# Mixture of experts beside attention: the second product with its operands exchanged, its result transposed back, and the loads and stores of the expert rounds reordered

### What is the reference?

```python
xn = layernorm(x)                                   # x is (4, 512, 128), float32
scores = einsum('bthr,buhr->bthu', xn @ Q, xn @ K) / sqrt(128)      # 16 heads of rank 64
attn = einsum('bthu,bud,hde->bte', softmax(scores), xn, VO)
gates = softmax(xn @ wg); expert = argmax(gates)    # 8 experts, top 1, capacity 320 tokens each
dispatched = rows of xn by expert                   # (8, 320, 128)
h = relu(dispatched @ w1 + b1)                      # w1 is (8, 128, 512)
expert_out = h @ w2 + b2                            # w2 is (8, 512, 128)
out = x + attn + gate * (expert_out at the token's slot)
```

### Which lines change?

The second product is computed with `w2` as stationary and the hidden layer as moving operand (four accumulating matmuls of 320 columns into one bank), so that its result has the output feature in the partitions. ScalarE copies it to SBUF and adds `b2` there, now one value for each partition; TensorE transposes it back in three pieces one round later, and VectorE copies these out. `w1_cur` has two buffers, `b2` is read as 8 rows and transposed together with `b1`, and `w1` of expert 1 is loaded earlier. In the SyncE queue the load of `w2` waits for the second product of the expert before, and the store of a result comes one round later. Four of ScalarE's six groups of copies for steps 22 and 23 are issued after the last round but one of its loop. The copy of the sums of step 18 is made ahead of the rounds. The transposes of the last expert's result stand behind the first two matmuls of the maxima of step 21.

```diff
         gate = sb("gate", [P, TILES])
-        w1_cur = sb("w1_cur", [D, F])
+        w1_cur = [sb(f"w1_cur{i}", [D, F]) for i in range(2)]
...
         b1_raw = eo[0][0:E * NF, 0, :]
+        b2_raw = eo[0][E * NF:E * NF + E, 0, :]
+        results = o_sb[1][:, 0:CAP]
         b1_sb = sb("b1_sb", [P, E, NF])
-        b2_sb = sb("b2_sb", [P, E, D])
+        b2_sb = sb("b2_sb", [P, E])
...
-        EOUT = [M[1], OUT[1]]
+
+        RESULT = [M[1][:, 0:CAP], OUT[1][:, 0:CAP]]
+        EOUT = OUT[0]
...
-            def load_w1(e):
-                if not (isinstance(e, int) and e == 0):
-                    sp.wait_ge(w1_ok, e)
-                sp.dma_start(w1_cur[:, :], w1_v[:, bass.ds(e, 1), :].rearrange("m o f -> m (o f)")).then_inc(w1_in, 16)
+            def load_w1(e, q):
+                if not (isinstance(e, int) and e < 2):
+                    sp.wait_ge(w1_ok, e - 1)
+                sp.dma_start(w1_cur[q][:, :], w1_v[:, bass.ds(e, 1), :].rearrange("m o f -> m (o f)")).then_inc(w1_in[q], 16)
...
                 sp.dma_start(w2_cur[q][:, :, :], w2_v[:, bass.ds(e, 1), :, :].rearrange("f o n m -> f (o n) m")).then_inc(w2_in[q], 16)
-
-            def load_b2(half):
-                e = slice(half * (E // 2), (half + 1) * (E // 2))
-                sp.dma_start(b2_sb[:, e, :], b2[e, :].rearrange("(o e) m -> o e m", o=1).to_broadcast([P, E // 2, D]))\
-                  .then_inc(bias_in, 16)
...
                     load_rows(e + 2, q)
-                    load_w1(e + 2)
-                if behind:
-                    store_rows(e - 1, 1 - q)
-                    if second:
-                        load_w2(e + 1, 1 - q)
+                    load_w1(e + 2, q)
+                if behind and second:
+                    sp.wait_ge(second_made, e)
+                    load_w2(e + 1, 1 - q)
+                if behind and not (isinstance(e, int) and e == 1):
+                    store_rows(e - 2, q)
...
                     sp.dma_start(b1_raw, b1.rearrange("e (n f) -> (e n) f", f=P)).then_inc(bias_in, 16)
-                    load_b2(0)
+                    sp.dma_start(b2_raw, b2).then_inc(bias_in, 16)
                 elif part == (2, 1):
-                    load_b2(1)
+                    load_w1(0, 0)
                 elif part == (2, 2):
-                    load_w1(0)
+                    load_w1(1, 1)
                 elif part == (2, 3):
...
-                    load_w1(1)
                     expert_io(0, 0, behind=False)
...
                     expert_io(E - 1, 1, ahead=False, second=False)
+                    store_rows(E - 2, 0)
                     store_rows(E - 1, 1)
...
             def weights_high(e, q):
-                act.wait_ge(w1_in, e * 16 + 16)
-                act.activation(w1_hi[q], w1_cur[:, :], ACT.Copy).then_inc(w1_hi_ok, 1)
+                act.wait_ge(w1_in[q], (e // 2) * 16 + 16)
+                act.activation(w1_hi[q], w1_cur[q][:, :], ACT.Copy).then_inc(w1_hi_ok, 1)
...
+            def copy_sums(s2):
+                act.wait_ge(o_made, s2.n + 1)
+                if s2.at_least(2):
+                    act.wait_ge(y_made, 2 * (s2.n - 1))
+                act.activation(o_sb[s2.par][:, :], OUT[0][:, :], ACT.Copy).then_inc(o_ok, 1)
+
             def beside(quad, k):
...
                 ahead(quad, k)
-                if s2.real() and not (ends and s2.n == HEADS - 1):
-                    act.wait_ge(o_made, s2.n + 1)
-                    if s2.at_least(2):
-                        act.wait_ge(y_made, 2 * (s2.n - 1))
-                    act.activation(o_sb[s2.par][:, :], OUT[0][:, :], ACT.Copy).then_inc(o_ok, 1)
+                copied = isinstance(quad, int) and (quad, k) == (EXPERTS_AT, 0)
+                if s2.real() and not (ends and s2.n == HEADS - 1) and not copied:
+                    copy_sums(s2)
                 if ends and s2.n == HEADS - 2:
...
                     weights_high(1, 1)
+                    copy_sums(Step(EXPERTS_AT, -2))
+
+                    def take_result(e, q):
+                        act.wait_ge(second_made, e + 1)
+                        if not (isinstance(e, int) and e == 0):
+                            act.wait_ge(eo_made, e)
+                        act.activation(results, RESULT[q], ACT.Identity, bias=b2_sb[:, bass.ds(e, 1)]).then_inc(result_ok, 1)
+
                     queries, keys = Step(EXPERTS_AT, 2), Step(EXPERTS_AT, 3)
...
-                    def two_experts_high(i):
+                    def beside_round(e, q, back=True, ahead=True):
+
+                        if back:
+                            take_result(e - 1, 1 - q)
+                        if ahead:
+                            act.wait_ge(hid_made, (e + 1) * NF)
+                            weights_high(e + 2, q)
+                            rows_high(e + 2, q)
+
+                    act.wait_ge(bias_ok, 1)
+                    beside_round(0, 0, back=False)
+                    beside_round(1, 1)
+                    with act.Fori(1, E // 2 - 1) as i:
                         for q in range(2):
-                            act.wait_ge(hid_made, (i * 2 + q - 1) * NF)
-                            weights_high(i * 2 + q, q)
-                            rows_high(i * 2 + q, q)
-
-                    two_experts_high(1)
+                            beside_round(i * 2 + q, q)
+                    beside_round(E - 2, 0, ahead=False)
                     lay_out_last(((k_hl[keys.slot], (hi_made[1], lo_made[1]), 1, k_hl_in[keys.slot]),
...
                                   (k_1h[keys.slot], (None, hi_made[1]), 1, k_1h_in[keys.slot])))
-                    with act.Fori(2, E // 2) as i:
-                        two_experts_high(i)
+                    take_result(E - 2, 0)
+                    take_result(E - 1, 1)
+                    act.wait_ge(eo_made, E)
...
                     link(dve.tensor_copy(b1_sb[:, :, :].rearrange("p e n -> p (e n)"), M[0][:, CAP:CAP + E * NF]))
-                    dve.wait_ge(bias_in, 48)
+                    dve.tensor_copy(b2_sb[:, :], M[0][:, CAP + E * NF:CAP + E * NF + E]).then_inc(bias_ok, 1)
...
                             if f == 0 and not (isinstance(e, int) and e < 2):
-                                dve.wait_ge(eo_made, e - 1)
+                                dve.wait_ge(second_made, e - 1)
                             dve.tensor_scalar(hid[q][:, f, :], SCbank[f][:, 0:CAP], b1_sb[:, bass.ds(e, 1), f],
...
                             dve.wait_ge(eo_out[q], (e // 2) * 32)
-                        bias = b2_sb[:, bass.ds(e, 1), :]
-                        dve.tensor_tensor(eo[q][:, 0:NC - 1, :], EOUT[q][:, 0:(NC - 1) * D].rearrange("p (c m) -> p c m", m=D),
-                                          bias.to_broadcast([P, NC - 1, D]), ALU.add)
+                        dve.tensor_copy(eo[q][:, 0:NC - 1, :], EOUT[:, 0:(NC - 1) * D].rearrange("p (c m) -> p c m", m=D))
                         c0, cn = CT[-1]
-                        dve.tensor_tensor(eo[q][0:cn, NC - 1, :], EOUT[q][0:cn, (NC - 1) * D:NC * D],
-                                          bias[0:cn].rearrange("p o m -> p (o m)"), ALU.add).then_inc(eo_ok, 1)
+                        dve.tensor_copy(eo[q][0:cn, NC - 1, :], EOUT[0:cn, (NC - 1) * D:NC * D]).then_inc(eo_ok, 1)
+
+                    def beside_round(e, q, back=True, ahead=True):
+                        hidden(e + 1, 1 - q)
+                        if back:
+                            result(e - 1, 1 - q)
+                        if ahead:
+                            rows_low(e + 2, q)
...
                     hidden(0, 0)
-                    hidden(1, 1)
-                    rows_low(2, 0)
-                    result(0, 0)
-                    hidden(2, 0)
-                    rows_low(3, 1)
-                    result(1, 1)
+                    beside_round(0, 0, back=False)
+                    beside_round(1, 1)
                     with dve.Fori(1, E // 2 - 1) as i:
-                        hidden(i * 2 + 1, 1)
-                        rows_low(i * 2 + 2, 0)
-                        result(i * 2, 0)
-                        hidden(i * 2 + 2, 0)
-                        rows_low(i * 2 + 3, 1)
-                        result(i * 2 + 1, 1)
-                    hidden(E - 1, 1)
+                        for q in range(2):
+                            beside_round(i * 2 + q, q)
+                    beside_round(E - 2, 0, ahead=False)
                     result(E - 2, 0)
...
                     maxima(s1, range(0, 2))
+                if isinstance(quad, int) and (quad, k) == (EXPERTS_AT, 0):
+                    transpose_results(E - 1)
                 if s.real():
...
+            def transpose_results(e):
+
+                pe.wait_ge(result_ok, e + 1)
+                if isinstance(e, int) and e == 0:
+                    pe.wait_ge(o_ok, 4 * EXPERTS_AT - 1)
+                else:
+                    pe.wait_ge(eo_ok, e)
+                for c, (c0, cn) in enumerate(CT):
```

(58 more changed lines are left out.)

### What does the profiler show before the change?

The page is one execution under the profiler, slowest core; times in us unless marked ns, Lnnn a source line. Parts: engine busy times, 40 slices in busy tenths (PEclk is TensorE's granted clock), DMA queues, the critical chain, the costliest instruction groups (busy, mean ns, idle before and its releaser), DMA issues.

```text
span 549.3 us, 10202 instructions
## 1 busy us (share of the span) xinstructions
PE 533.2 (97%) x2785; PEld 440.7 (80%) x2785; DVE 451.2 (82%) x780; ACT 410.5 (75%) x734; POOL 245.2 (45%) x206
## 2 busy tenths in 40 slices
PE   7699999999999899999999999999999999999997
PEld 6467888888887788888888888888888888888876
DVE  5989888988888544788888888888888888888884
ACT  4667887889886121688888888888888888888884
POOL 6324964888865111485333277333332423333321
PEclk9999999999999989999999999999999999999999
DMA  5884767866655643255555555455555455455510
GB/s 153 142 162 101 132 146 153 222 173 182 168 138 141 188 122 113 67 148 144 127 134 134 126 143 122 120 123 126 134 134 126 121 125 120 122 128 134 144 48 19
DMA packets 58038, 72.87 MB, mean 133 GB/s; under 512 B 8752, under 2 KB 31568, under 8 KB 58000
## 3 DMA queue, kind: packets, MB, share of 16 engines
q1 hardware_dynamic: 55232, 65.72, 47.3%
q0 software_dynamic: 2048, 5.51, 5.7%
q10 hardware_dynamic: 720, 1.18, 0.9%
HBM read 11.29 MB, written 4.72 MB: 29 GB/s over the span
## 4 chain that ended last, share of the span: by engine, by line
PE 88%; DVE 4%; DMA 3%; issue 2%; SPq 2%; ACT 1%; POOL 0%; DVEq 0%; POOLq 0%; ACTq 0%
PE OUT L1338 10%; PE OUT L1340 10%; PE OUT L1339 10%; PE M L1223 10%; PE SC L1306 10%; PE SC L1307 10%; PE OUT L1374 10%; PE OUT L1262 3%; PE M L1457 2%; PE OUT L1263 2%; PE OUT L1264 2%; PE OUT L1457 2%; DMA k_1h<-hi_made 2%; PE M L1251 1%; DVE negmax L970 1%
## 5 line engine op out<-in xcount | busy, mean ns | idle before, releaser
L598 POOL TENSOR_TENSOR acc<-acc,y_sb 128x512 f32<-128x512 f32 x62 | 125.5, 2025 | 233.4 <-ACT y_sb L802 227.3
L970 DVE TENSOR_REDUCE negmax<-M 128x1 fp32r<-128x512 f32 x256 | 170.1, 685 | 29.4 <-PE M L1223 26.2
L1083 DVE TENSOR_TENSOR p_lo<-probs,p_hi 128x1024 fp32r<-128x1024 f32 x128 | 166.4, 1300 | 24.9 <-ACT p_hi L814 24.8
L809 ACT ACTIVATE probs<-SC 128x1024 f32<-128x1024 f32 x128 | 133.1, 1040 | 61.4 <-PE SC L1307 61.3
L814 ACT ACTIVATE p_hi<-SC 128x1024 fp32r<-128x1024 f32 x128 | 133.7, 1044 | 0.0
L1306 PE MATMUL SC<-q_hh,k_hl 128*128 128x512 f32 x256 | 100.8, 394 | 0.7 <-DVE W L939 0.6
L1223 PE MATMUL M<-k_hl,q_hh 128*128 128x512 f32 x256 | 96.8, 418 | 3.7 <-DVE negmax L970 1.9
L1338 PE MATMUL OUT<-p_hi,xa 128*128 128x512 f32 x252 | 100.3, 398 | 0.0
L1307 PE MATMUL SC<-q_ml,k_1h 128*128 128x512 f32 x256 | 100.0, 391 | 0.0
L1340 PE MATMUL OUT<-p_lo,xa 128*128 128x512 f32 x252 | 99.7, 395 | 0.0
L1339 PE MATMUL OUT<-p_hi,xa 128*128 128x512 f32 x252 | 99.6, 395 | 0.0
(11 more groups left out here) (193 smaller groups left out, 596.4 us busy)
## 6 DMA issues: line engine op xcount, KB each, us to landing
q_hh<-hi_made SPq DMA_DIRECT2D x122, 128.0 KB, 2.4
q_ml<-lo_made SPq DMA_DIRECT2D x61, 128.0 KB, 2.4
k_hl<-hi_made SPq DMA_DIRECT2D x60, 128.0 KB, 2.4
k_hl<-lo_made SPq DMA_DIRECT2D x60, 128.0 KB, 2.4
k_1h<-hi_made SPq DMA_DIRECT2D x60, 128.0 KB, 2.4
w_cur<-W SPq DMA_DIRECT2D x58, 128.0 KB, 2.1
w_cur<-in_L_ffn_w SPq DMA_DIRECT2D x16, 256.0 KB, 2.9
expert_rows_in<-eo POOLq DMA_DIRECT2D x4, 320.0 KB, 5.4
```

What stands on the lines that cost most here:

```text
L598: pool.tensor_tensor(acc[:, b, :, :], acc[:, b, :, :], y_sb[s2.par][:, :, :], ALU.add).then_inc(acc_ok, 1)
L809: act.activation(probs[half][:, :], SC[half][:, :], ACT.Exp, scale=SCALE)
L970: dve.tensor_reduce(negmax[s.par][:, j % 2, j // 2 * 32:j // 2 * 32 + 1], M[j % 2][:, :], AX.X, ALU.max, negate=True).then_inc(max_ok, 1)
L1083: dve.tensor_tensor(lo, probs[half][:, :], hi.bitcast(fp32), ALU.subtract).then_inc(p_lo_ok, 1)
```

### What were the times without the change?

| | |
|---|---|
| time, median of 3 runs (lowest to highest) | 549.73 us (548.45 to 553.2) |
| the profiled execution's own time | 551.3 us |
| its span in the profile, mean granted TensorE clock | 549.3 us, 0.997 |
| busy: TensorE matmul, VectorE, ScalarE, GpSimd | 533.2, 451.2, 410.5, 245.2 us |
| expert rounds, from the first transposes to the first matmul of attention behind them | 173.3 to 221.3 us |
| TensorE busy from 180 to 190, 190 to 200, 200 to 210 us | 9.88, 7.97, 10.00 us of 10 |
| granted clock in the same three stretches | 1.00, 0.83, 1.00 |

### What happened to the run time?

The edit saved 1.1% of the run time.

The changed kernel takes 543.49 us (median of 4 runs, 542.63 to 544.12) beside 549.44 us before (4 runs). The ratio is 0.9886, with a 95% interval of 0.9862 to 0.991: faster by 1.1%, or 6.0 us between the two medians. The profiled execution took 543.03 us, with a span of 541.2 us at a granted clock of 0.998.

What follows compares the result with a forecast made beforehand. TensorE was taken to bound the kernel, pausing almost nowhere but once in the expert rounds. The terms 3.7 + 2.4 - 0.7 - 0.5 = 4.9 us took 549.7 to 544.8 us, range 542.5 to 548.0 us.

Steps and rivals of the forecast that it cites:

- That one pause of TensorE goes away: Expert rounds: TensorE's 2.15 us idle time before the late rows of expert 4 was expected to go.
- Its size, 3.7 us: Pause at expert 4: 2.15 us idle, plus 1.16 on the second product and 0.41 on three transposes at reduced clock.
- That the pause came from a late load beside competing copies: Rows of expert 4 took 5.60 us to land beside ScalarE's small copies; load issued earlier, most copies moved to the end.
- The swapped product, 3.0 to 2.2 us: Second product per expert: 24 passes of 128 columns, about 3.0 us, become eight of 320 at 0.276 us, 2.2 us.
- The three transposes back, 0.52 us for an expert: New transposes of each result cost 0.52 us; an expert still saves about 0.3 us, eight of them 2.4 us.
- New waiting, 0.7 us at the end and 0.5 us in the rounds: Last result's copies and transposes before the output product cost 0.7 us; further handovers between engines in the rounds 0.5 us.
- the sum of 4.9 us: Whole forecast gain: 3.7 for the pause plus 2.4 for the swap, less 0.7 and 0.5 of new waiting.
- The way to the other side: Expert rounds: 320-column passes disappoint, rounds wait for ScalarE's copy, pause moves; transposes (4.2 us) outweigh the rest: 552 us.

### Why the forecast of 544.8 us held, with two terms that missed in opposite ways

The main cause of the gain has two parts. With all but the swapped product in place (loads ahead of stores that lag by a round, two buffers for `w1`, four groups of copies late) the kernel went from 549.85 to 547.29 us: the new order takes away a pause of TensorE, worth 2.6 us. The whole change runs at 0.9886 of before and that kernel at 0.9953, so the swapped product adds the other 3.7 us: a shorter second product, 2.16 instead of 3.0 us for each expert, against three transposes of 0.33 us. Together that is 6.3 us, as the ratio of the whole change has it; its two medians, 549.44 and 543.49 us, lie 6.0 us apart.

The time came inside the range, but on the side that I had held less likely: I gave 0.37 to more than 1% faster and 0.59 to within 1%, and it was 1.1% faster.

- **That one pause of TensorE goes away: right.** Before, TensorE stood idle for 2.15 us until the rows of expert 4 had landed. After the change no transposes of rows have a pause before them, and TensorE is busy for 10.00 of 10 us from 190 to 200 us, where it was busy for 7.97.
- **Its size, 3.7 us: too large.** I read it from one execution, with 1.57 us of slow work behind the pause. A second profile of the kernel before shows 1.46 us of pause and no slow work. The kernel without the swap gained 2.6 us in the times. Beside that second profile its trace is 1.9 us shorter in this stage, 1.5 of it the pause and 0.3 a wait for `w2` of the last expert that I had not named; the rest of the 2.6 us is not placed, as the pause differs between executions.
- **That the pause came from a late load beside competing copies: right, and either remedy takes it away.** With only the copies moved late the rows of expert 4 were asked for at the same place, 185.93 and 186.52 us, and landed in 2.5 instead of 5.6 us. That pause was gone, a wait of 0.89 us for `w1` came in its place, and the kernel gained 1.6 us. With only the copies put back in the changed kernel the time is unchanged (543.31 beside 543.49 us), since the rows are asked for at 183.94 us, 5.7 us ahead of their use, and have landed by 186.9, in 2.4 and 2.3 us, although copies are issued from 185.13 us on. The copies are called small in the forecast; each moves 128 KB, as much as the larger piece of the rows.
- **The swapped product, 3.0 to 2.2 us: right.** It takes 2.16 us. The time of a float32 pass went by its columns, as I had taken it: 0.276 us for 320 forecast, 0.27 measured. The old one did worse than its columns say: 24 passes of 128 columns took 3.0 us, 0.125 each. The Trainium skill, "FP8 and Floating Point Precision", TensorE Precision Notes, says that true float32 takes four passes through the array. The trace agrees roughly: a float32 matmul of the second product is two instructions here of 0.27 us each for 320 columns, 0.54 us, where the matmuls of the first product, one instruction each for the same 320 columns, are 0.147 us apart, so 3.7 times as much.
- **The three transposes back, 0.52 us for an expert: the term that missed most.** I took the length of the transposes of rows. They took 0.33 us. With it an expert saves 3.0 - 2.16 - 0.33 = 0.51 us and not 0.3, which is what the rounds show, 5.37 against 4.85 us. Eight of them are 4.1 us instead of 2.4 (2.2 by my own terms, 3.0 - 2.2 - 0.52 = 0.28 each).
- **New waiting, 0.7 us at the end and 0.5 us in the rounds: right in kind, too large.** From the start of the last expert's product to the output product behind it the kernel took 222.76 - 218.30 = 4.46 us before and 215.19 - 210.44 = 4.75 us after. The product itself fell by 0.84 us, so the end grew by 1.13 us; two groups of transposes are about 0.65 of it, and waiting and handovers the other 0.5. In the rounds one is 0.2 us longer than the others and the rest wait for nothing: 4.1 - 0.5 - 0.2 = 3.4 us is what the two traces with and without the swap differ by at that point (218.61 and 215.19 us, with the rounds begun at 173.45 and 173.44), beside 3.7 us in the times.

So it was in part luck that the sum of 4.9 us was near 6.0: a pause counted 1.1 us too high met a swap counted 2.5 us too low (1.2 us net, where 3.7 were measured). The two causes that I named are the two that were found.

**The way to the other side** that I named was real in one of its three conditions, though not in this kernel. It said that passes of 320 columns might not gain by their number, that each round might wait for ScalarE's copy, and that the pause might only move to another load, and gave 552 us. The first did not come (2.16 us a product), the second neither (no pause of TensorE ends on that copy). The third did, where only the product was swapped: with the old queue, one `w1` buffer and the copies early the kernel took 557.44 us, with idle times of 3.33, 1.91, 1.83, 0.84 and 0.68 us and with two second products of 4.1 instead of 2.42 us. There the store of a result, which the swap delays by nearly a round because it has first to be transposed back, stands in SyncE's queue ahead of the load of the next rows. The queue waited 20.2 us in total for results, where it was 14.4 in the kernel before. In the changed kernel it waits 5.0 us for results and 10.5 for second products ahead of loads of `w2`, and TensorE has no pause from either. That it is the queue's order that the swap needs is read from the chain of waits in that kernel, and two other runs bear it out: with one `w1` buffer alone, or with the copies early alone, the changed kernel stays at 544.49 and 543.31 us, so neither by itself makes up the 14 us. The combination of those two was not run, so their joint effect under the new order stays open.

### What carries over to other kernels?

Two halves of a change can be worth more, or less, together than alone: here the new order gave 2.6 us by itself, the shorter product with its transposes cost 7.6 us by itself, and both gave 6.0. Before you lengthen the way of a result to its store, look at what stands behind the store in the same queue, and move loads ahead of it. And read the size of a pause that ends on a transfer from more than one execution.

### What did the runs show of the hardware?

A pause did not always slow the work behind it. Behind idle times of 2.15 us in the kernel before, and of 3.33 and 1.91 us in the one with the swap alone, the next second product took 4.23, 4.09 and 4.11 us instead of 3.07 and 2.42. The granted clock of the stretch from 192 to 197 us of the first was 0.66 (0.50, the lower level of 1.2 GHz, from 192 to 195 us, right behind the pause, in which it had been 1.00):

```profile
192.00:197.00 5.00, 4.97 (x27) 4.33 (x27) 0.49 (x1) 0.95 (x2) 1.27 (x1) 0.66 0.49 145
```

Behind 1.46 us in the second profile of the kernel before, the same stretch was at 1.00, and behind 1.83 us in the kernel with the swap alone the product took 2.39 us, as long as without a pause. So the same pause, in the same program, cost 1.46 us in one execution and 3.7 in another.

Three float32 transposes took 0.33 us where their results have 128 columns throughout (the parts of the product turned back), and 0.52 us where the last has 64 rows (the rows of an expert). In the group with 64 rows the weight load of that last transpose has 0.17 us of idle time before it, about the difference; why it waits stays open.
